# Sums of squares with 32 weight columns in four parts of the array, and a head's small columns read in place

## The chip, the cores and the metric

The kernel runs on all 8 cores of one Trainium2 chip. Each core takes two of the sixteen sequences and computes all heads for them; the cores don't talk to each other. The metric is the device time of the slowest core, in microseconds.

## The reference

For a hidden state x of shape (16, 256, 256), with xn = layernorm(x), the output is x + attention(xn) + ffn(xn).

Attention is a gated delta rule with 16 heads of width 128:

```
q, k, v = silu(causal conv of 4 taps(xn @ Wq, Wk, Wv))       # conv weights per channel
g = exp(-softplus(xn @ Wfa @ Wfb + dt_bias) * exp(A_log));   beta = sigmoid(xn @ Wb)
q = q / sqrt(sum(q*q) + 1e-6) * 128**-0.5;   k = k / sqrt(sum(k*k) + 1e-6)
per token:  S = S * g;  delta = (v - k S) * beta;  S = S + k delta;  o = q S
o = o / sqrt(mean(o*o) + 1e-6) * norm_w * sigmoid(xn @ Wga @ Wgb);   attention = o @ Wo
```

The ffn has ternary weights (1024 hidden columns) and is computed once for each core.

## The kernel before

A core has 512 tokens as NC = 4 chunks of 128. Channels lie on the partitions (128) and tokens on the free axis. The recurrence is solved in blocks: for the distances h = 1, 2, 4, ... 128, `level(u, h)` on TensorE multiplies the later halves with the earlier ones, `up(u, h)` on VectorE and GpSimd carries the gates one level on, and `inv_m`/`inv_t` invert the triangular blocks in 64x64 parts.

The order of the work is written out by hand, one list for each engine, with semaphores between them. `now(eng, u, names)` waits for a step of this head, `before` for the step of the head before, `older` for two heads before. `pipeline(step)` calls `step(a, b, c, d, e, p)` for each head: a is the head in its levels, b the one before it (in its inversion and output), c the next one (projections, convolutions, first level), d two before (its scaling), e two ahead (its weights). So in a turn each engine works on up to five heads.

What the change touches:

- `key_norms(u)` (PE, line 385): the sum of k*k over the 128 channels for each token. The squares `ksq` are the weights, 64 tokens at a time (`t0:t0 + H`), the moving side is SUMS = 4 columns of ones. The result of a half chunk lies on 64 partitions of bank bY. `chunk_halves()` gives 8 pieces, which alternate between partitions 0 to 63 and 64 to 127. It stands between `v_turn` (128x128 transposes) and `diagonal` (line 392, again 64 weight columns in the two halves). It waits for ksq_ok and cv3_q. VectorE's `norms` reads the sums.
- `out_norms(u)` (PE, line 532): the same for the squares of the output `osq`, in bS. It stands in a turn after `level(a, 2)` (line 422) and before `inv_t(b, 2)` (line 464, 64x64 parts), and waits for os_ok (GpSimd's `out_squares`, line 1448) and og_raw. VectorE's `out_norms` reads it.
- A float32 matmul shows in the trace as two records of LDWEIGHTS and two of MATMUL.
- `small_cols(u)` (POOL, line 1417): copies the 16 small columns of a head from `smalls[:, u.h, :]` into `sm`. It is the first instruction of GpSimd's `step`, ahead of `up(a, 2)`; before the pipeline it stands after `split(Unit(0), 0)`, behind a wait for decay_ok = 2. The columns are the taps of the three convolutions, dt_bias, and -exp(A_log), which ScalarE and VectorE make in `smalls` at the start (decay_ok 1 and 2).
- Those who read `sm`: `tap` (ACT, line 778), `gate_parts` (ACT, lines 783 and 784), `gate_out` (ACT, line 800), `conv` (DVE, line 1086).

Of the kernel before, what the change touches and what calls it, by code (L numbers as in the profile page):

```python
# [10 lines left out]
ALU = mybir.AluOpType  # L11
ACT = mybir.ActivationFunctionType
AX = mybir.AxisListType

P = 128
# [3 lines left out]
NC = TOK // P  # L19
# [7 lines left out]
SUMS = 4  # L27
SB = 32
H = P // 2
# [10 lines left out]
C_Q, C_K, C_V, C_DT, C_A = 0, 4, 8, 12, 13  # L40
# [6 lines left out]
K_OSC = K_SM + NLEV * SB  # L47
K_HALF = K_OSC + H
K_NHALF = K_HALF + NC
K_ONES = K_NHALF + NC  # L50
# [38 lines left out]
def build(nc, x_d, wh_d, wgb_d, sm_d, wfg_d, wb_d, wo_d, nw_d, wup_d, wgt_d, wdn_d, const_d, out_d):  # L89

    ctx = ExitStack()
    with ctx:
        def sb(name, shape, dt=F32):

            return ctx.enter_context(nc.sbuf_tensor(name, shape, dt))

        def bank(name):

            return ctx.enter_context(nc.psum_tensor(name, [P, 512], F32))

        cst = sb("cst", [P, K_COLS])
        smalls = sb("smalls", [P, HEADS, 16])
# [34 lines left out]
        def free_slots(h0, n):  # L137
# [6 lines left out]
        acc = sb("acc", [P, 3, TOK])  # L144
# [6 lines left out]
        whi = [sb(f"whi{p}", [P, WCOLS], F32R) for p in range(2)]  # L151
        wlo = [sb(f"wlo{p}", [P, WCOLS], F32R) for p in range(2)]
        wgb = sb("wgb", [P, P])
        sm = sb("sm", [P, 16])
        gbuf = sb("gbuf", [P, TOK])
        grel = sb("grel", [P, TOK])
        vv = sb("vv", [P, TOK])

        G = {1 << n: sb(f"G{1 << n}", [P, TOK >> n]) for n in range(7)}
        KQ = sb("KQ", [P, 2, TOK])  # L160
        KL = sb("KL", [P, TOK])
        ksq = sb("ksq", [P, TOK])
# [24 lines left out]
        osq = sb("osq", [P, TOK])  # L187
# [3 lines left out]
        bX, bY, bG, bA, bB, bT, bS, bM = [bank(f"bank{i}") for i in range(8)]  # L191
# [6 lines left out]
        S = {}  # L198
# [13 lines left out]
                      "kq16", "kq32", "kq64", "kq128", "ev0", "ev1", "ev2", "ev4", "ev8", "ev16", "ev32",  # L212
                      "k64_ok", "t1_ok", "t2_ok", "t4_ok", "t8_ok", "t16_ok", "t32_ok", "s1_ok", "s2_ok", "s4_ok", "s8_ok", "s16_ok", "s32_ok", "r_ok", "og_raw", "st_ok",
                      "og_ok"],
            "POOL": ["wh_lo", "sm_ok", "g_sum", "os_ok", "kl2", "kl4", "kl8", "kl16", "kl32", "kl64", "kl128", "nh_ok",
                     "mb0", "mb1", "mb2", "wo_ok", "rr_ok"],
        }

# [33 lines left out]
        def value(name, n):  # L252

            steps = next((f for f in COUNTED.values() if name in f), [name])
            return n * len(steps) + steps.index(name) + 1
# [3 lines left out]
        def now(eng, u, *names):  # L259

            for n in names:
                eng.wait_ge(S[n], value(n, u.n))

        def before(eng, u, *names):

            for n in names:
                if u.n > 0:
                    eng.wait_ge(S[n], value(n, u.n - 1))
# [16 lines left out]
        def constant_wait(eng):  # L285

            eng.wait_ge(S["const_in"], 32)
# [6 lines left out]
        def chunk_halves():  # L294

            return [(c, c * P + s * H, slice(s * H, (s + 1) * H)) for c in range(NC) for s in range(2)]

        def level64_part(f, k):

            return bB[f * H:(f + 1) * H, :].rearrange("p (b f k s) -> p b f k s", b=NB, f=2, k=2)[:, :, f, k, :]  # L300

        def conv_bank(u, i):

            return bfirst_v if u.h == 0 and i == 2 else bconv[i]
# [5 lines left out]
        def const(c0, n):  # L310

            return cst[:, c0:c0 + n]
# [37 lines left out]
        def _(pe):  # L350
            mm = nc.tensor.matmul
# [28 lines left out]
            def key_norms(u):  # L380


                now(pe, u, "ksq_ok", "cv3_q")
                for c, t0, rows in chunk_halves():
                    last = mm(bY[rows, (NC + c) * H:(NC + c) * H + SUMS], ksq[:, t0:t0 + H], const(K_ONES, SUMS), start=True, stop=True)
                last.then_inc(S["ssk_mm"], 1)

            def diagonal(u):
# [139 lines left out]
            def out_norms(u):  # L528

                now(pe, u, "os_ok", "og_raw")  # L530
                for c, t0, rows in chunk_halves():
                    last = mm(bS[rows, c * H:c * H + SUMS], osq[:, t0:t0 + H], const(K_OSC, SUMS), start=True, stop=True)
                last.then_inc(S["st_mm"], 1)

            def spread(u):
# [7 lines left out]
            def step(a, b, c, d, e, p):  # L543
# [43 lines left out]
                if c:  # L587
                    key_norms(c)
                    diagonal(c)
# [121 lines left out]
            gu, first = whole, Unit(0)  # L711
# [50 lines left out]
        def _(act):  # L762
            A = nc.scalar.activation
# [9 lines left out]
            def tap(u, n):  # L773

                i, c0 = {"k": (0, C_K), "q": (1, C_Q), "v": (2, C_V)}[n]
                now(act, u, "sm_ok", f"proj_{n}")
                before(act, u, f"silu_{n}")
                A(acc[:, i, :], conv_bank(u, i)[:, :], ACT.Copy, scale=sm[:, c0 + 3:c0 + 4]).then_inc(S[f"tap_{n}"], 1)  # L778

            def gate_parts(u):  # L780

                now(act, u, "sm_ok", "proj_g")
                A(grel[:, :], bG[:, :], ACT.Relu, bias=sm[:, C_DT:C_DT + 1])
                A(gbuf[:, :], bG[:, :], ACT.Abs, bias=sm[:, C_DT:C_DT + 1]).then_inc(S["g_read"], 1)

            def gate_exp(u):

# [8 lines left out]
            def gate_out(u):  # L796

                now(act, u, "g_sum")
                before(act, u, "kq1", "kq2", "kl2")
                A(G[1][:, :], gbuf[:, :], ACT.Exp, scale=sm[:, C_A:C_A + 1]).then_inc(S["g_ready"], 1)  # L800

            def silu(u, n):

# [251 lines left out]
            gu, first = whole, Unit(0)  # L1055
# [19 lines left out]
        def _(ve):  # L1075
            TT2 = nc.vector.tensor_tensor
            TS = nc.vector.tensor_scalar
            STT = nc.vector.scalar_tensor_tensor

            def conv(u, n, j):  # L1080

                i, c0 = {"k": (0, C_K), "q": (1, C_Q), "v": (2, C_V)}[n]
                now(ve, u, f"tap_{n}" if j == 1 else f"cv{j - 1}_{n}")
                a = acc[:, i, :].rearrange("p (b t) -> p b t", b=NB)[:, :, j:T]
                s = conv_bank(u, i)[:, :].rearrange("p (b t) -> p b t", b=NB)[:, :, 0:T - j]
                STT(a, s, sm[:, c0 + 3 - j:c0 + 4 - j], a, ALU.mult, ALU.add).then_inc(S[f"cv{j}_{n}"], 1)  # L1086

            def first(u):

# [291 lines left out]
            for t in (Tx, AQ[0], AQ[1]):  # L1381
                last = nc.vector.memset(t[:], 0.0)
# [27 lines left out]
        def _(gp):  # L1410
            GT = nc.gpsimd.tensor_tensor

            def small_cols(u):

                constant_wait(gp)
                before(gp, u, "cv3_k", "cv3_q", "cv3_v", "g_ready")
                nc.gpsimd.tensor_copy(sm[:, :], smalls[:, u.h, :]).then_inc(S["sm_ok"], 1)

            def up(u, h):

                if h == 1:
                    now(gp, u, "g_ready", "silu_k")
                    before(gp, u, "lv128_mm", "kq4", "kl4")
                else:
                    now(gp, u, f"lv{h}_mm", f"kl{h}")
                    if h < 64:
                        before(gp, u, f"kq{4 * h}", f"kl{4 * h}")
                if h < 64:
                    g2 = halves(G[h][:, :], 1)
                    GT(G[2 * h][:, :].unsqueeze(2), g2[:, :, 0, :], g2[:, :, 1, :], ALU.mult)  # L1430
                    o = halves(KL[:, :], h)[:, :, 0, :]
                    s = halves(kq[:, 0, :], h)[:, :, 0, :] if h == 1 else o
                    g = g2[:, :, 1, :].to_broadcast([P, TOK // (2 * h), h])
                else:
                    o = KL[:, :].rearrange("p (b f t) -> p b f t", b=NB, f=4)[:, :, 0, :]
                    s = o
                    g = G[64][:, :].rearrange("p (b f) -> p b f", b=NB)[:, :, 1:2].to_broadcast([P, NB, 64])
                GT(o, s, g, ALU.mult).then_inc(S[f"kl{2 * h}"], 1)  # L1438
# [17 lines left out]
            def scaled_masks(u, i):  # L1456

                now(gp, u, "b2_ok")
                before(gp, u, f"ev{LEVELS[2 * i + 1]}")
                for n in (2 * i, 2 * i + 1):  # L1460
                    last = GT(mb[:, n, :, :], const(K_SM + SB * n, SB).unsqueeze(1).to_broadcast([P, NC, SB]),  # L1461
                              b2n[:, :].unsqueeze(2).to_broadcast([P, NC, SB]), ALU.mult)
                last.then_inc(S[f"mb{i}"], 1)
# [12 lines left out]

            def step(a, b, c, d, e, p):

                if c:
                    small_cols(c)  # L1480
                up(a, 2)
                scaled_masks(a, 1)
                if d:
                    scales(d)
                spare(a.h, 2)
                up(a, 4)
                scaled_masks(a, 2)
                spare(a.h, 4)
                up(a, 8)
                if c and a.h > 0:  # L1490
                    gate_sum(c)
                spare(a.h, 8)
                norms(a)
                up(a, 16)
                spare(a.h, 16)
                output_weights(a)
                up(a, 32)
                spare(a.h, 32)
                if e:
                    split(e, p)  # L1500
                if c and a.h == 0:
                    gate_sum(c)
                up(a, 64)
                spare(a.h, 64)
                if c:
                    up(c, 1)
                    scaled_masks(c, 0)
                if b:
                    out_squares(b, 1 - p)
# [29 lines left out]
            first = Unit(0)  # L1539
            constant_wait(gp)  # L1540
            layer_rstd(whole)
            split(Unit(0), 0)
            gp.wait_ge(S["decay_ok"], 2)
            small_cols(first)
            gate_sum(first)
            split(Unit(1), 1)
            up(first, 1)
# [56 lines left out]
```

## Time and profile before

| | |
|---|---|
| median of 3 runs | 544.72 us (544.52 to 580.38) |
| the profiled execution | 545.28 us, span of its slowest core 543.4 us (cores 539.0 to 543.4) |
| mean granted TensorE clock of the cores | 0.981 to 0.991 |
| busy, slowest core | PE 499.0 us (92%), PEld 393.8 (72%), DVE 395.9 (73%), ACT 340.0 (63%), POOL 326.4 (60%) |
| shares of the chain that ended last | PE 78%, issue 9%, DVE 7%, DMA 3%, POOL 2% |

PE is TensorE's matmuls, PEld its weight loads, DVE VectorE, ACT ScalarE, POOL GpSimd. The span goes from a core's first instruction to its last; the device time has a little around it. The ends of matmuls are modelled, and a merged row's length runs from the first start to the last end, so spacing has to be worked out from the starts.

### The profile page before, as it was taken

The numbers are of one execution on the slowest core, as the hardware profiler recorded it, in microseconds if no ns is written. First come the engines' busy times: TensorE is split into PE (matmuls) and PEld (weight loads), VectorE is DVE, ScalarE is ACT, GpSimd is POOL, SyncE is SP. The second block draws the span as 40 slices with busy tenths as digits, with TensorE's granted clock in tenths as the row PEclk, the third lists the DMA queues.
The fourth block names the chain that finished last, engine by engine and source line by source line (L and its number), as shares of the span: only waits on it lengthen the run. The fifth ranks groups of instructions, "written<-read, shape, count | busy, mean of one in ns | idle before, by whom it ended". The sixth has DMA issues, their size and how long they took to land.

```text
span 543.4 us, 17471 instructions; the slowest of 8 cores (539.0 to 543.4 us)
## 1 busy us (share of the span) xinstructions
PE 499.0 (92%) x6738; PEld 393.8 (72%) x6738; DVE 395.9 (73%) x901; ACT 340.0 (63%) x701; POOL 326.4 (60%) x438
## 2 busy tenths in 40 slices
PE   1966687999999999999999999999999999999995
PEld 1555576777777777777777777777777777777774
DVE  5997775978787878787878787878787878643212
ACT  2455474677777777777777777777777776514120
POOL 2157594767676767676767676767676766551101
PEclk9988798999999999999999999999999999999999
DMA  7910001010101010101010101010101000000001
GB/s 233 310 41 2 0 2 35 7 37 7 36 8 36 8 36 6 38 7 35 8 36 7 37 6 37 8 35 8 37 6 36 7 3 8 1 2 6 1 2 40
DMA packets 6417, 16.51 MB, mean 30 GB/s; under 512 B 960, under 2 KB 3136, under 8 KB 5824
## 3 DMA queue, kind: packets, MB, share of 16 engines
q1 hardware_dynamic: 6336, 15.39, 9.0%
q8 instruction: 55, 0.90, 0.7%
q14 instruction: 26, 0.21, 0.1%
HBM read 14.86 MB, written 0.52 MB: 28 GB/s over the span
## 4 chain that ended last, share of the span: by engine, by line
PE 78%; issue 9%; DVE 7%; DMA 3%; POOL 2%; SPq 1%; ACT 0%; POOLq 0%; DVEq 0%; ACTq 0%
PE bank L422 10%; PE bank L448 9%; PE bank L464 8%; PE bank L356 7%; PE bank L358 4%; PE bank L357 4%; PE bank L439 3%; PE bank L526 3%; DMA slots<-wdn_dram 3%; PE bank L685 3%; PE bank L539 3%; PE bank L466 2%; PE bank L514 2%; PE bank L431 2%; PE bank L474 2%
## 5 line engine op out<-in xcount | busy, mean ns | idle before, releaser
L1430 POOL TENSOR_TENSOR G<-G 128x256 f32<-128x256 f32 (+2 forms) x96 | 66.3, 691 | 82.3 <-PE bank L422 58.9
L1086 DVE SCALAR_TENSOR_TENSOR acc<-bank,sm,acc 128x510 f32<-128x510 f32 x144 | 106.4, 739 | 12.3 <-ACT acc L778 11.1
L1122 DVE TENSOR_TENSOR KQ<-KQ,G 128x512 f32<-128x512 f32 (+1 forms) x112 | 77.0, 688 | 32.7 <-PE bank L431 20.6
L1438 POOL TENSOR_TENSOR KL<-KL,G 128x256 f32<-128x256 f32 x96 | 69.7, 726 | 5.0 <-PE bank L431 5.0
L448 PEld LDWEIGHTS bank<-Tm,L 64*64 64x64 f32 x1280 | 43.9, 134 | 33.3 <-issue 31.7
L844 ACT ACTIVATE M<-bank 128x256 f32<-128x256 f32 x80 | 30.3, 379 | 57.5 <-PE bank L448 57.1
L1461 POOL TENSOR_TENSOR mb<-cst,b2n 128x128 f32<-128x128 f32 x96 | 48.8, 527 | 19.5 <-DVE b2n L1109 19.5
L464 PE MATMUL bank<-M,Tt 64*64 64x64 f32 x1152 | 59.6, 224 | 0.2 <-issue 0.2
L422 PE MATMUL bank<-KQ,KL 128*64 128x64 f32 x1280 | 55.3, 229 | 2.8 <-POOL KL L1438 1.7
L1448 POOL TENSOR_TENSOR osq<-osq,qsq 128x512 f32<-128x512 f32 x16 | 20.6, 1285 | 61.6 <-ACT osq L909 61.6
L448 PE MATMUL bank<-Tm,L 64*64 64x64 f32 x1280 | 54.5, 224 | 1.0
L422 PEld LDWEIGHTS bank<-KQ,KL 128*64 128x64 f32 x1280 | 44.3, 138 | 14.4 <-issue 10.3
L464 PEld LDWEIGHTS bank<-M,Tt 64*64 64x64 f32 x1152 | 47.2, 134 | 8.6 <-issue 3.7
L356 PE MATMUL bank<-xh,whi 128*128 128x512 f32 x96 | 48.2, 502 | 1.6 <-DVE acc L1086 1.6
L1169 DVE TENSOR_TENSOR Tm<-bank,Tm 128x128 f32<-128x128 f32 (+1 forms) x80 | 23.0, 287 | 33.1 <-PE bank L464 23.0
L778 ACT ACTIVATE acc<-bank,sm 128x512 f32<-128x512 f32 x48 | 33.0, 687 | 19.3 <-issue 15.4
L357 PE MATMUL bank<-xl,whi 128*128 128x512 f32 x96 | 38.7, 403 | 0.0
L1475 POOL TENSOR_TENSOR wlo<-wraw,whi 128x896 fp32r<-128x896 f32 x16 | 33.8, 2110 | 7.8 <-ACT whi L915 7.8
L358 PE MATMUL bank<-xh,wlo 128*128 128x512 f32 x96 | 38.3, 398 | 0.0
L896 ACT ACTIVATE U<-bank,b 128x128 f32<-128x128 f32 x64 | 20.0, 364 | 25.6 <-PE bank L506 20.5
L685 PE MATMUL bank<-wo,OG 128*128 128x256 f32 x128 | 34.9, 396 | 0.8 <-DVE OG L1200 0.8
L1142 DVE COPY_PREDICATED AQc<-cst,bank 128x128 f32<-128x128 uint32 x96 | 31.9, 332 | 0.0
(154 smaller groups left out, 1196.1 us busy)
## 6 DMA issues: line engine op xcount, KB each, us to landing
wraw<-wh_dram SPq DMA_DIRECT2D x16, 448.0 KB, 3.4
wo<-wo_dram SPq DMA_DIRECT2D x1, 2048.0 KB, 20.4
slots<-wup_dram SPq DMA_DIRECT2D x1, 1024.0 KB, 10.5
slots<-wgt_dram SPq DMA_DIRECT2D x1, 1024.0 KB, 13.3
slots<-wdn_dram SPq DMA_DIRECT2D x1, 1024.0 KB, 15.8
wgb<-wgb_dram SPq DMA_DIRECT2D x16, 64.0 KB, 1.8
xt<-x_dram SPq DMA_DIRECT2D x1, 512.0 KB, 4.6
out_dram<-xt SPq DMA_DIRECT2D x2, 256.0 KB, 2.1
```

The source lines that it names most:

```text
L356: mm(bnk[:, :], whi[p][:, cols], hi, start=first, stop=False)
L357: mm(bnk[:, :], whi[p][:, cols], lo, start=False, stop=False)
L358: return mm(bnk[:, :], wlo[p][:, cols], hi, start=False, stop=last)
L422: last = mm(bnk[rows, c * H:(c + 1) * H].rearrange("p (k n h) -> p k n h", k=2, h=h), left[:, t0:t0 + H], right, start=True, stop=True)
L448: last = mm(bM[rows, c * H:(c + 1) * H], L[p][rows, LEVELS.index(h), c, :], Tm[rows, c, :], start=True, stop=True)
L464: last = mm(bT[rows, c * H:(c + 1) * H], Tt[rows, c, :], M[rows, c, :], start=True, stop=True)
L685: last = mm(out_cols(out_bank, c), OG[:, u.h, c * P:(c + 1) * P], wo[:, u.h, :], start=(u.h == 0 and c % 2 == 0), stop=(u.h == HEADS - 1 a ...
L1086: STT(a, s, sm[:, c0 + 3 - j:c0 + 4 - j], a, ALU.mult, ALU.add).then_inc(S[f"cv{j}_{n}"], 1)
L1122: TT2(o, o, g, ALU.mult).then_inc(S[f"kq{2 * h}"], 1)
L1430: GT(G[2 * h][:, :].unsqueeze(2), g2[:, :, 0, :], g2[:, :, 1, :], ALU.mult)
L1438: GT(o, s, g, ALU.mult).then_inc(S[f"kl{2 * h}"], 1)
L1461: last = GT(mb[:, n, :, :], const(K_SM + SB * n, SB).unsqueeze(1).to_broadcast([P, NC, SB]), b2n[:, :].unsqueeze(2).to_broadcast([P, NC, S ...
```

## The change

`key_norms` and `out_norms` go over quarters of a chunk: 16 matmuls with 32 weight columns (SB = 32), whose results lie in turn on partitions 0 to 31, 32 to 63, 64 to 95 and 96 to 127. The tile `sm`, its semaphore and GpSimd's copy go; ScalarE and VectorE read their columns in `smalls`. `gate_out` of head 0 waits for decay_ok itself.

```diff
+        def quarters():
+
+            return [(c, c * P + q * SB, slice(q * SB, (q + 1) * SB)) for c in range(NC) for q in range(P // SB)]
...
 key_norms:
                 now(pe, u, "ksq_ok", "cv3_q")
-                for c, t0, rows in chunk_halves():
-                    last = mm(bY[rows, (NC + c) * H:(NC + c) * H + SUMS], ksq[:, t0:t0 + H], const(K_ONES, SUMS), start=True, stop=True)
+                for c, t0, rows in quarters():
+                    last = mm(bY[rows, (NC + c) * H:(NC + c) * H + SUMS], ksq[:, t0:t0 + SB], const(K_ONES, SUMS), start=True, stop=True)
...
 out_norms:
                 now(pe, u, "os_ok", "og_raw")
-                for c, t0, rows in chunk_halves():
-                    last = mm(bS[rows, c * H:c * H + SUMS], osq[:, t0:t0 + H], const(K_OSC, SUMS), start=True, stop=True)
+                for c, t0, rows in quarters():
+                    last = mm(bS[rows, c * H:c * H + SUMS], osq[:, t0:t0 + SB], const(K_OSC, SUMS), start=True, stop=True)
...
 tap:
-                now(act, u, "sm_ok", f"proj_{n}")
+                now(act, u, f"proj_{n}")
-                A(acc[:, i, :], conv_bank(u, i)[:, :], ACT.Copy, scale=sm[:, c0 + 3:c0 + 4]).then_inc(S[f"tap_{n}"], 1)
+                A(acc[:, i, :], conv_bank(u, i)[:, :], ACT.Copy, scale=smalls[:, u.h, c0 + 3:c0 + 4]).then_inc(S[f"tap_{n}"], 1)
 gate_parts:
-                now(act, u, "sm_ok", "proj_g")
+                now(act, u, "proj_g")
 (its two instructions, and conv on VectorE, read smalls[:, u.h, ...] in the same way)
 gate_out:
                 now(act, u, "g_sum")
+                if u.h == 0:
+                    act.wait_ge(S["decay_ok"], 2)
...
-            def small_cols(u):
-
-                constant_wait(gp)
-                before(gp, u, "cv3_k", "cv3_q", "cv3_v", "g_ready")
-                nc.gpsimd.tensor_copy(sm[:, :], smalls[:, u.h, :]).then_inc(S["sm_ok"], 1)
...
 GpSimd's step:
-                if c:
-                    small_cols(c)
                 up(a, 2)
...
             split(Unit(0), 0)
-            gp.wait_ge(S["decay_ok"], 2)
-            small_cols(first)
             gate_sum(first)
```

## Rows read from the trace of the kernel before

**Rows 1.** The page: busy time by engine, and TensorE's granted clock in 40 slices.
```profile
PE 499.0 (92%) x6738; PEld 393.8 (72%) x6738; DVE 395.9 (73%) x901; ACT 340.0 (63%) x701; POOL 326.4 (60%) x438
...
PEclk9988798999999999999999999999999999999999
```

**Rows 2.** Windows of one head: length, busy us (instructions) by engine, clock, DMA.
```profile
255.35:282.42 27.07, 26.67 (x401) 21.07 (x399) 21.74 (x53) 20.04 (x41) 19.01 (x27) 1.00 0.07 22
```

**Rows 3.** Waits from 150 to 480 us: us in total, times, longest.
```profile
DVE KQ L1122 <- PE bank L431: 14.3, 12, 1.2
...
PE bank L439 <- DVE KQ L1122: 3.1, 10, 0.3
...
PE bank L514 <- ACT U L896: 0.7, 1, 0.7
```

**Rows 4.** The chain that ended last, 247 to 275 us: start, us, what.
```profile
248.81 0.56 PE bank L385 x16
249.37 0.52 PE bank L392 x16
...
256.24 0.56 PE bank L532 x16
256.80 0.61 PE bank L464 x16
```

**Rows 5.** Timeline of PE, four short windows: start, us, what, parts and shapes.
```profile
244.82 0.51 PE L474 MATMUL bank<-Tm,LT 64*64 64x64 f32 x6
...
248.82 0.50 PE L385 MATMUL bank<-cst,ksq 128*64 128x4 f32 x12
...
248.74 0.23 PE L385 MATMUL bank<-cst,ksq 128*64 128x4 f32 x2
...
22.78 1.60 PE L625 MATMUL bank<-wb,xn 128*128 128x16 f32 x13
```

**Rows 6.** Timeline of PE in `inv_t` at h = 32.
```profile
242.71 0.24 PE L464 MATMUL bank<-M,Tt 64*64 64x64 f32 x1
242.73 0.27 PE L466 MATMUL bank<-Tt,M 64*64 64x64 f32 x1
242.79 0.22 PE L464 MATMUL bank<-M,Tt 64*64 64x64 f32 x1
```

**Rows 7.** Timelines of POOL, PE and ACT around `out_norms` of a turn.
```profile
254.83 1.29 POOL L1448 TENSOR_TENSOR osq<-osq,qsq 128x512 f32<-128x512 f32 x1 [2.06 <-ACT osq L909]
256.06 0.19 POOL L1417 COPY sm<-smalls 128x16 f32<-128x16 f32 x1
...
257.21 0.74 POOL L1438 TENSOR_TENSOR KL<-KL,G 128x256 f32<-128x256 f32 x1
...
256.17 0.64 PE L532 MATMUL bank<-cst,osq 128*64 128x4 f32 x16
...
257.92 0.39 PE L358 MATMUL bank<-xh,wlo 128*128 128x512 f32 x1
...
258.85 0.69 PE L422 MATMUL bank<-KQ,KL 128*64 128x64 f32 x16
...
256.29 0.69 ACT L783 ACTIVATE grel<-bank,sm 128x512 f32<-128x512 f32 x1 [1.13 <-POOL sm L1417]
...
257.57 1.28 ACT L767 ACT_TABLE_LOAD   x1
258.87 0.69 ACT L778 ACTIVATE acc<-bank,sm 128x512 f32<-128x512 f32 x1
```

**Rows 8.** The chain that ended last, near the first `key_norms`.
```profile
36.02 1.22 DVE KQ L1092
```

**Rows 9.** Timelines of DVE and ACT at the start.
```profile
10.76 0.18 DVE L1386 TENSOR_SCALAR smalls<-smalls 128x16 f32<-128x16 f32 x1
...
19.84 0.69 ACT L778 ACTIVATE acc<-bank,sm 128x512 f32<-128x512 f32 x1 [1.26 <-PE bank L358]
...
27.40 0.72 ACT L800 ACTIVATE G<-gbuf,sm 128x512 f32<-128x512 f32 x1 [0.34 <-POOL gbuf L1443]
```

More of the change, by code:

```diff
@@ L153, in build @@
         wgb = sb("wgb", [P, P])
-        sm = sb("sm", [P, 16])
         gbuf = sb("gbuf", [P, TOK])
@@ L214, in build @@
                       "og_ok"],
-            "POOL": ["wh_lo", "sm_ok", "g_sum", "os_ok", "kl2", "kl4", "kl8", "kl16", "kl32", "kl64", "kl128", "nh_ok",
+            "POOL": ["wh_lo", "g_sum", "os_ok", "kl2", "kl4", "kl8", "kl16", "kl32", "kl64", "kl128", "nh_ok",
                      "mb0", "mb1", "mb2", "wo_ok", "rr_ok"],
@@ L775, in tap @@
                 i, c0 = {"k": (0, C_K), "q": (1, C_Q), "v": (2, C_V)}[n]
-                now(act, u, "sm_ok", f"proj_{n}")
+                now(act, u, f"proj_{n}")
                 before(act, u, f"silu_{n}")
-                A(acc[:, i, :], conv_bank(u, i)[:, :], ACT.Copy, scale=sm[:, c0 + 3:c0 + 4]).then_inc(S[f"tap_{n}"], 1)
+                A(acc[:, i, :], conv_bank(u, i)[:, :], ACT.Copy, scale=smalls[:, u.h, c0 + 3:c0 + 4]).then_inc(S[f"tap_{n}"], 1)
             def gate_parts(u):
-                now(act, u, "sm_ok", "proj_g")
-                A(grel[:, :], bG[:, :], ACT.Relu, bias=sm[:, C_DT:C_DT + 1])
-                A(gbuf[:, :], bG[:, :], ACT.Abs, bias=sm[:, C_DT:C_DT + 1]).then_inc(S["g_read"], 1)
+                now(act, u, "proj_g")
+                A(grel[:, :], bG[:, :], ACT.Relu, bias=smalls[:, u.h, C_DT:C_DT + 1])
+                A(gbuf[:, :], bG[:, :], ACT.Abs, bias=smalls[:, u.h, C_DT:C_DT + 1]).then_inc(S["g_read"], 1)
             def gate_exp(u):
@@ L798, in gate_out @@
                 now(act, u, "g_sum")
+                if u.h == 0:
+                    act.wait_ge(S["decay_ok"], 2)
                 before(act, u, "kq1", "kq2", "kl2")
-                A(G[1][:, :], gbuf[:, :], ACT.Exp, scale=sm[:, C_A:C_A + 1]).then_inc(S["g_ready"], 1)
+                A(G[1][:, :], gbuf[:, :], ACT.Exp, scale=smalls[:, u.h, C_A:C_A + 1]).then_inc(S["g_ready"], 1)
             def silu(u, n):
@@ L1085, in conv @@
                 s = conv_bank(u, i)[:, :].rearrange("p (b t) -> p b t", b=NB)[:, :, 0:T - j]
-                STT(a, s, sm[:, c0 + 3 - j:c0 + 4 - j], a, ALU.mult, ALU.add).then_inc(S[f"cv{j}_{n}"], 1)
+                STT(a, s, smalls[:, u.h, c0 + 3 - j:c0 + 4 - j], a, ALU.mult, ALU.add).then_inc(S[f"cv{j}_{n}"], 1)
             def first(u):
```

## The prediction

> **What bounds the kernel now.** I read the page first: TensorE is busy for 92% of the span against 73% for VectorE, 63% for ScalarE and 60% for GpSimd, and its granted clock is at its full level but for the start [rows 1]. Busy shares are averages, so I next cut the middle of the run into stretches of one head. Six in a row take 27.07 us each, with TensorE busy for 26.7, at a clock of 1.00 [rows 2]. The waits of TensorE say the same: over 330 us, or 12 heads, it waited 3.1 us for VectorE at `level128`, 0.7 us for ScalarE once, and for little else [rows 3]. So the loop over the heads is bound by the rate at which TensorE gets through its own list, and what counts is how long a block of matmuls holds it. That the chain of waits shows: a block of 8 float32 matmuls of one head has 16 records there (two per matmul) and holds the chain for 0.52 to 0.62 us [rows 4]. The two blocks that are changed, `key_norms` (line 385) and `out_norms` (line 532), hold it for 0.56 us each, 16 times in the run.
>
> **What a record costs.** The price of the new blocks isn't in the trace, since no matmul of before has 32 weight columns. I work it out from the spacing of starts within a block: the length of a merged row less the duration of its last record, by the number of steps. Line 474 works in one part of the array alone, 64 weight columns and 64 moving ones: (0.51 - 0.22) / 5 = 58 ns a record [rows 5]. Line 385 has 64 weight columns and 4 moving ones, in two parts: 12 records, six pairs, (0.50 - 0.20) / 5 = 60 ns a pair [rows 5]. The two records of a pair start together [rows 5], so the two parts work side by side, and 4 moving columns are no faster than 64: the weights set the pace. Line 625, with 128 weight columns and 16 moving ones, has (1.60 - 0.26) / 12 = 111 ns a record [rows 5]. From 59 to 111 ns for 64 more weight columns is 0.8 ns a column with some 7 ns fixed, so my estimate for 32 weight columns is 59 - 26 = 33 ns a record in its part, if the line goes on straight below 64.
>
> **Part 1, four parts.** Each changed block gets 16 matmuls, 32 records, instead of 8 and 16. With two parts it takes 8 rounds of 59 ns = 0.47 us and 0.1 us around it. With four parts that really work side by side it is 32 / 4 = 8 rounds of 33 ns = 0.26 us: a saving of 0.21 us. This is the best end. It needs a record of the fourth part to be taken ahead of the second record of the first. At h = 32, a record of line 466 starts 0.02 us after one of line 464 and ahead of the next one [rows 6], so records do overtake between parts; across four parts no row shows it. The other end is the rate at which records reach the array. The trace shows single pairs together, but never a long stretch with more than one record in 59 / 2 = 29 ns. If 29 ns is a limit of delivery and not of the weights, 32 records take 0.94 us: a loss of 0.47 us a block. I take a value near the good end, since all three spacings follow the weight columns and two records at a time do start together, but not the end itself, since 64 instructions in 0.26 us is one in 4 ns where 14.6 is what the trace shows sustained. I put the saving at 0.15 us a block.
>
> **The change of layout.** Between blocks with different parts the chain has more than between equal ones: `diagonal`, after `key_norms` with the same parts, takes 0.52 us, while a block of 16 records with as many weight and moving columns that follows another layout takes 0.61 [rows 4]. After the change `diagonal` follows a block of four parts, so it gets this 0.10 us. `out_norms` stands between `level` at h = 2 (two parts over all rows) and `inv_t` (64x64 parts): the step out of it is there already; the step into it is new. It is hidden: `out_norms` waits for GpSimd's sum of squares, which ends at 254.83 + 1.29 = 256.12, and it starts at 256.17 [rows 7]. I take 0, and 0.10 for the upper bound.
>
> The Trainium skill ("TensorEngine Tiling (Array Packing)", section Key Properties) says that changing the tiling mode drains the engine; by that rule there is a step to pay at each change, and the trace agrees, with 0.10 us [rows 4].
>
> **Part 2, the copy on GpSimd.** It takes 0.19 us on GpSimd a head, and `gate_parts` on ScalarE waits 1.13 us for it [rows 7]. None of that is TensorE's. In its place ScalarE starts 1.1 us earlier; the table load ends at 257.57 + 1.28 = 258.85 and the tap of the keys starts at 258.87 behind it [rows 7]. Then it will wait for the projection, whose last matmul ends at 257.92 + 0.39 = 258.31 [rows 7], so the tap gains 0.5 us and so do the convolutions on VectorE. GpSimd's `up(a, 2)` comes at least the 0.19 us earlier, and its `kl4` was ready at 257.95 already, where `level` at h = 4 starts at 258.85 [rows 7]. All of it is slack. TensorE's own remaining wait, at `level128`, hangs on VectorE's `up(a, 64)` behind `level64`, which this does not touch. The only thing of GpSimd that TensorE waits for is the sum of squares at `out_norms`, and that waits for ScalarE's square of the output, behind the last matmul of `output`; no copy stands ahead of it in the queue. So I take 0. Reading a column of `smalls` in place of `sm` changes no size. The added wait of `gate_out` for `decay_ok` in head 0 is over at 10.94, and the instruction runs at 27.40 [rows 9]; nothing queued behind it notices. The first tap, at 19.84, waited for TensorE and not for a copy [rows 9], so the start gains nothing.
>
> **The sum.** A head: 2 x -0.15 + 0.10 = -0.20 us. Of the 16 heads the first `key_norms` lies in the start, where VectorE is the chain [rows 8], and one more block or so lies where the tail has waits of its own; I count 15 of each: -3.0 us. The profiled execution took 545.28 us (span 543.4), so 542.3; the median of the runs shown is 0.56 lower, 544.72, and gives **541.8 us**. With all 0.21 us in both blocks it is 15 x -0.32 = -4.8 us, 539.9; with 0.05 us saved in each, it is level, 544.7. What a measurement of this kernel can tell from no change is about 2%, 11 us.
>
> **The rivals.**
> - Four parts bring nothing. Either 32 weight columns cost a record as much as 64 (a floor under the line that I drew straight), or only two parts work at a time, as when a fourth record can't overtake. The first gives blocks as long as now, plus 0.10 to 0.20 us of layout: +1.5 to +3 us. The second gives 16 rounds of 33 ns = 0.53 us, +0.06 a block and the layout: 15 x 0.22 to 0.32 = +3.3 to +4.8 us. Together 546.2 to 549.5. For it: nothing in the trace has gone below 58 ns in one part. Against it: only 7 of the 59 ns are left as fixed when 111 and 59 are laid on a line, so a floor near 58 would be a coincidence.
> - The records themselves are the limit (slower). At 29 ns a head gains 2 x 0.47 + 0.10 to 0.20 = 1.04 to 1.14 us, or +16 to +17 us: 561. It begins to cost where 32 records need more than the 0.47 us of now, at 15 ns each, and passes 2% where a head loses 11 / 15 = 0.73 us, at 24 ns each. For it: no sustained stretch is faster than 29 ns. Against: that 29 is exactly half of the 58 ns that one part alone shows with half as many records, so the weights explain it without a second limit.
> - The copy was worth something. If TensorE's wait for VectorE at `level128` (0.3 us a head [rows 3]) vanishes since VectorE's queue runs earlier, 15 x 0.3 = 4.5 us come on top: 537.3. Against: VectorE itself sits idle 14.3 / 12 = 1.2 us ahead of that instruction, for TensorE's line 431 [rows 3].
>
> The Trainium skill ("TensorEngine Tiling (Array Packing)", section Instruction Overhead) speaks for the slower rival: a matmul costs some 60 cycles whatever it streams, and one should not take a tiling factor from a dimension that is already small. At 2.4 GHz that is 25 ns a record, 32 of them 0.80 us; the sum by it would be 15 x (2 x 0.33 + 0.10) = +11 us, 556. The pairs that start together in two parts [rows 5] speak against such a cost between parts; the mean of 29 ns doesn't decide it.
>
> **How the numbers follow.** Saving as worked out, 539.5 to 544.7: 0.42. Four parts bring nothing, 545 to 549.5: 0.28. Records are the limit, 555 to 562: 0.17. The copy counts, 536 to 539: 0.08. Something larger on either side: 0.02 faster, 0.03 slower. The range goes from 537.0 to 556.5, which leaves out the far end of the slower rival and the outer cases. Faster by over 2% (under 533.8) needs more than both blocks can give but for their whole length: 0.02. Slower by over 2% (over 555.6): 0.19. Within: 0.79.
>
> **What would show it.** The chain of waits in the loop: `key_norms` and `out_norms` at about 0.4 us each instead of 0.56, `diagonal` at 0.62 instead of 0.52, and a head at 26.9 us. The spacing of starts at 32 columns tells the cases apart: groups of four some 33 ns apart (as worked out), groups of four 58 ns apart or of two 33 ns apart (nothing gained), single records 25 to 29 ns apart (slower). ScalarE's relu has no more wait for GpSimd, and TensorE's waits stay as they are. I am wrong if 32 weight columns don't come cheaper than 64, or if 64 instructions in a row can't be delivered in 0.4 us.

## The result, and the profile after

The changed kernel takes **541.25 us** (median; 540.47 to 541.56), against 544.7 before: a ratio of 0.9936, 95% interval 0.9916 to 0.9955. That is 3.5 us, clear of zero and inside the 2% within which I called it the same; the forecast was 541.8. Some executions of every kernel are slow ones, in which cores of one die or of both ran at a lower granted clock and the time was some per cent longer; medians, ratios and comparisons here leave them out.

The page of the slowest core, to be laid beside [rows 1]: 512 more pairs of records on TensorE, and 4.3 us less of busy time.

```profile
PE 494.7 (92%) x7250; PEld 389.0 (72%) x7250; DVE 394.2 (73%) x901; ACT 339.6 (63%) x701; POOL 323.4 (60%) x422
...
PEclk9978798999999999999999999999999999999999
```

A window of one head (length, then busy us and instructions of PE, PEld, DVE, ACT, POOL, then clock and DMA). A head takes 26.78 us where it took 27.07 [rows 2]. TensorE has 0.29 us less to do, and the idle time in a head is the same 0.40 us: the work it lost is the gain, and no wait came in its place.

```profile
253.20:279.98 26.78, 26.38 (x432) 20.75 (x431) 21.59 (x53) 20.00 (x42) 18.88 (x26) 1.00 0.07 22
```

The chain that ended last, same turn as [rows 4] (start, us, what). `key_norms` (now line 388) and `out_norms` (535) went from 0.56 to 0.37 us each, `diagonal` (395) from 0.52 to 0.61: 2 x -0.19 + 0.09 = -0.29 us. The block behind `out_norms` (467) stayed at 0.61.

```profile
246.89 0.37 PE bank L388 x32
247.26 0.61 PE bank L395 x16
...
254.22 0.37 PE bank L535 x32
254.60 0.61 PE bank L467 x16
```

The timeline of PE in three short windows of `key_norms`, beside [rows 5]. Four records start together, in the time from 246.82 to 246.86. Then 27 records take (0.38 - 0.17) / 26 = 8 ns from start to start, so four parts have a round of 32 ns; the forecast from the line through 64 and 128 columns was 33.

```profile
246.82 0.21 PE L388 MATMUL bank<-cst,ksq 128*32 128x4 f32 x4
...
246.88 0.38 PE L388 MATMUL bank<-cst,ksq 128*32 128x4 f32 x27
...
246.82 0.43 PE L388 MATMUL bank<-cst,ksq 128*32 128x4 f32 x32
```

The timeline of ACT and POOL around `out_norms`, beside [rows 7]. The relu no longer waits for GpSimd. The tap of the keys comes behind a wait of 0.54 us for the projection (line 361), no longer straight behind the table load. GpSimd's `up(a, 2)` waits 0.21 us for `level` now. All of this moved, and none of it is seen in TensorE's list.

```profile
253.04 0.68 ACT L786 ACTIVATE grel<-bank,smalls 128x512 f32<-128x512 f32 x1
253.61 0.69 ACT L787 ACTIVATE gbuf<-bank,smalls 128x512 f32<-128x512 f32 x1
254.32 1.28 ACT L770 ACT_TABLE_LOAD   x1
256.14 0.69 ACT L781 ACTIVATE acc<-bank,smalls 128x512 f32<-128x512 f32 x1 [0.54 <-PE bank L361]
...
252.81 1.30 POOL L1447 TENSOR_TENSOR osq<-osq,qsq 128x512 f32<-128x512 f32 x1 [2.06 <-ACT osq L914]
254.32 0.91 POOL L1429 TENSOR_TENSOR G<-G 128x128 f32<-128x128 f32 x1 [0.21 <-PE bank L425]
```

The waits of PE from 150 to 480 us (us in total, times, longest), beside [rows 3]; the first line here is one more of before. "issue" means that the engine waited for nothing that the profile shows. Ahead of `level128` (line 439, now 442) TensorE stood idle 12 times for 3.6 us in all, before and after: the same.

```profile
PE bank L439 <- issue: 0.5, 2, 0.3
...
PE bank L442 <- DVE KQ L1127: 2.8, 9, 0.3
PE bank L442 <- issue: 0.8, 3, 0.3
PE bank L517 <- ACT U L901: 0.7, 1, 0.7
```

For the experiments I took the length of a head as the spacing of VectorE's reciprocal in `norms`, which runs once a head, over the 13 heads from the third to the last, on each core. It is 27.06 to 27.09 us before and 26.77 to 26.78 after, on all cores. It tells a tenth of a microsecond apart, where the run as a whole can't: the slowest core is picked by the turns before them, and there the cores of one and the same run (here that of the kernel before) differ by some 4 us (the reciprocal of the second head lies between 86.4 and 90.9 us).

### The profile page after: what moved, and what is told of

Same layout as the page of the kernel before. It is cut to its first block, busy times and chain, and to the rows that moved or that the text cites. A ratio compares the mean times of both kernels' runs of the same rounds, so it can differ in the third digit from the quotient of the medians.

```text
span 538.6 us, 18430 instructions; the slowest of 8 cores (534.7 to 538.6 us)
## 1 busy us (share of the span) xinstructions
PE 494.7 (92%) x7250; PEld 389.0 (72%) x7250; DVE 394.2 (73%) x901; ACT 339.6 (63%) x701; POOL 323.4 (60%) x422
## 4 chain that ended last, share of the span: by engine, by line
PE 78%; issue 9%; DVE 7%; DMA 3%; POOL 2%; SPq 1%; ACT 0%; POOLq 0%; DVEq 0%; ACTq 0%
PE bank L425 11%; PE bank L451 9%; PE bank L467 8%; PE bank L359 7%; PE bank L361 4%; PE bank L360 4%; PE bank L442 3%; PE bank L529 3%; DMA slots<-wdn_dram 3%; PE bank L688 3%; PE bank L542 3%; PE bank L469 2%; PE bank L517 2%; PE bank L434 2%; PE bank L477 2%
## 5 line engine op out<-in xcount | busy, mean ns | idle before, releaser
L1429 POOL TENSOR_TENSOR G<-G 128x256 f32<-128x256 f32 (+2 forms) x96 | 72.0, 750 | 83.0 <-PE bank L425 60.7
L1091 DVE SCALAR_TENSOR_TENSOR acc<-bank,smalls,acc 128x510 f32<-128x510 f32 x144 | 106.5, 740 | 5.5 <-ACT acc L781 4.2
L1127 DVE TENSOR_TENSOR KQ<-KQ,G 128x512 f32<-128x512 f32 (+1 forms) x112 | 74.6, 666 | 32.6 <-PE bank L434 20.6
L1460 POOL TENSOR_TENSOR mb<-cst,b2n 128x128 f32<-128x128 f32 x96 | 42.9, 466 | 19.4 <-DVE b2n L1114 19.4
L781 ACT ACTIVATE acc<-bank,smalls 128x512 f32<-128x512 f32 x48 | 32.9, 686 | 32.7 <-PE bank L361 32.2
```

The costliest lines, as they stand in the source:

```text
L1091: STT(a, s, smalls[:, u.h, c0 + 3 - j:c0 + 4 - j], a, ALU.mult, ALU.add).then_inc(S[f"cv{j}_{n}"], 1)
L1127: TT2(o, o, g, ALU.mult).then_inc(S[f"kq{2 * h}"], 1)
```

## The experiments

All ratios are to the kernel before on the same chip. Times are medians.

**1. Which part made the gain.** Two kernels with one half of the change each.

`sums_only`: before, with

```diff
-for c, t0, rows in chunk_halves():   (64 weight columns)
+for c, t0, rows in quarters():       (32)     in key_norms and out_norms; sm and its copy stay
```

> The kernel before, with the two sums of squares in quarters and nothing else: the copy on GpSimd stays. Theory (weights set the pace, the copy is off TensorE's path): the whole gain is here, a head at 26.77 to 26.79 us in place of 27.08, and 540.5 to 541.5 us, ratio 0.993. Rival (the copy's earlier ScalarE carries a part of it): the ratio stays at 0.995 or above and a head at 26.85 or more.

Measured: 541.12 us, ratio 0.9930 (0.9916 to 0.9944), a head at 26.78 to 26.79 on every core. Its ACT timeline still has the wait for the copy:

```profile
254.80 0.69 ACT L787 ACTIVATE grel<-bank,sm 128x512 f32<-128x512 f32 x1 [1.13 <-POOL sm L1421]
```

`copy_only`: after, with both sums back in halves.

```diff
-for c, t0, rows in quarters():
+for c, t0, rows in chunk_halves():
```

> The change without its quarters: the copy goes, both sums of squares stay in halves. Theory: no change, a head at 27.07 us, 544.7 us, ratio 0.999 to 1.001, though ScalarE's relu no longer waits 1.1 us for GpSimd. Rival: 543.5 or less, ratio 0.998 or less, with a head under 27.0.

Measured: 544.61 us, ratio 0.9995 (0.9987 to 1.0004), a head at 27.08 to 27.09. So all of the gain is the quarters, and taking away the copy that kept ScalarE waiting 1.1 us a head was worth nothing.

**2. What the two blocks are worth.** `keys_only`: after, with only `out_norms` back in halves.

> The changed kernel with out_norms back in halves, so only key_norms is in quarters. Theory (0.19 us saved in the block, 0.10 us given back by the change of layout ahead of diagonal): a head at 26.98 us, 0.09 to 0.10 less than before, 543.2 us, ratio 0.997. Rival (each block is worth the same half of the gain): a head at 26.92, 542.3 us, ratio 0.9955.

Measured: 543.88 us, ratio 0.9984 (0.9972 to 0.9996), a head at 26.97 to 27.03 on the mean (most take 26.97; one, on five of the cores, is 0.3 to 0.6 us longer). The chain has

```profile
245.25 0.37 PE bank L388 x32
245.62 0.61 PE bank L395 x16
252.59 0.57 PE bank L535 x16
```

The two blocks are not worth the same: `key_norms` gives 0.09 to 0.10 us a head net of what `diagonal` gives back, `out_norms` the other 0.2.

**3. Do records overtake, and how far?** `part_by_part`: after, with another order of the 16 matmuls.

```diff
-for c in range(NC) for q in range(P // SB)]
+for q in range(P // SB) for c in range(NC)]
```

> The changed kernel with the order of the 16 matmuls turned: the four chunks of one part follow each other, then the next part, in both blocks. The work is the same. If records overtake each other over any distance, the four parts still work side by side: 541 us. If none overtakes, 32 records follow each other at 32 ns: 1.0 us a block, a head at 28.1, 560 us. My own guess is that a record is taken ahead of some 16 others and no more, so that two parts work at a time: 16 rounds of 32 ns = 0.5 us and 0.1 around, +0.25 us a block, 548 to 549 us.

Measured: 556.58 us, ratio 1.0211 (1.0192 to 1.0229), a head at 27.65. The timeline of PE has the block at

```profile
250.75 0.88 PE L388 MATMUL bank<-cst,ksq 128*32 128x4 f32 x32
```

or (0.88 - 0.17) / 31 = 23 ns a record, against 8. At 32 ns a record in a part that is 1.4 parts at work on the mean: the next part's first record starts 0.15 us into the block, ahead of three records of the part before, but never do all four parts work together. The same work in the wrong order makes the change a loss, larger than its gain.

`pairs_in_order`: after, with two chunks of a part ahead of two of the next.

```diff
-for c in range(NC) for q in range(P // SB)]
+for c2 in (0, 2) for q in range(P // SB) for c in (c2, c2 + 1)]
```

> The changed kernel with the 16 matmuls of both blocks in another order: two chunks of a part follow each other, then two of the next part. If a record is started ahead of at most three that still wait for their parts (what the starts in part_by_part suggest), a block takes 0.38 to 0.40 us from first to last start in place of 0.26, so some 0.12 us more in each, a head at 27.0 us, 544.5 us. If it may pass two only: 0.48 us, 0.21 more, a head at 27.2, 547.5 us. If it may pass seven or more: no change, 541 us.

Measured: 541.18 us, ratio 0.9928 (0.9910 to 0.9946), a head at 26.84 to 26.85: 0.035 us a block more than in the changed kernel, not 0.12.

```profile
247.20 0.47 PE L388 MATMUL bank<-cst,ksq 128*32 128x4 f32 x32
```

(0.47 - 0.17) / 31 = 10 ns a record. My rule of three records passed was made up from the starts of `part_by_part` and doesn't hold. What decides how far a record is taken ahead stays open; that the reach covers two matmuls of a part nearly in full and four badly is what is shown.

**4. Is the rate good over a longer stretch?** `sums_twice`: after, each sum done twice, with the same result.

```diff
-for c, t0, rows in quarters():
+for c, t0, rows in quarters() * 2:
```

> The changed kernel with each of the two sums of squares done twice over, 64 records in a block (the second writes the same values). Theory (the weights set the pace also over a long stretch): 8 more rounds of 32 ns, +0.25 us a block, a head at 27.28 us, 548.5 us, ratio 1.007. Rival (the block of 32 was only fast since its instructions lay in the queue already, and delivery is slower than 8 ns a record): the second half has wider gaps; at 9.4 ns an instruction, 19 ns a record, +0.6 us a block, a head at 28.0 us, 559 us.

Measured: 560.02 us, ratio 1.0271 (1.0251 to 1.0292). Neither theory: the time is near the rival's 559 and the mean head, 27.95, near its 28.0, but not for its reason, so that is chance. The block is what I expected of the weights, (0.72 - 0.17) / 63 = 9 ns a record (timeline of PE), and its second half is no slower than its first:

```profile
253.68 0.72 PE L388 MATMUL bank<-cst,ksq 128*32 128x4 f32 x64
```

and 21 of the 104 heads (13 on each of eight cores) take 27.33 to 27.35 us. But the mean is 27.95 and single heads take up to 30.4: TensorE stands still behind the blocks, in `level` (line 425) and `solve_x` (501), 39 times for over 0.35 us between 120 and 455 us, waiting for nothing that the profile shows. Waits of PE on core 6, 120 to 455 us:

```profile
PE bank L425 <- issue: 4.7, 7, 1.0
PE bank L442 <- DVE KQ L1127: 3.4, 11, 0.3
PE bank L501 <- issue: 1.0, 2, 0.7
```

**5. A version that goes on in this direction.** `diagonal` makes 64x64 products of which only each token with itself is used. `diagonal_too`:

```diff
 diagonal:
-for c, t0, rows in chunk_halves():
-    last = mm(bY[rows, c * H:(c + 1) * H], kq[:, 0, t0:t0 + H], kq[:, 1, t0:t0 + H], ...)
+for c, t0, rows in quarters():
+    c0 = c * H + rows.start % H
+    last = mm(bY[rows, c0:c0 + SB], kq[:, 0, t0:t0 + SB], kq[:, 1, t0:t0 + SB], ...)
```

> The changed kernel, and diagonal goes over the same quarters with 32 weight and 32 moving columns (only the products of a token with itself are used behind it; the two off-diagonal quarters of each 64x64 block keep what the bank held and are multiplied by zero). Theory: it follows key_norms without a change of layout and takes 8 rounds of 32 ns, 0.25 to 0.27 us in the chain in place of 0.62; a head at 26.43 us, 536 us, ratio 0.984. Rival 1 (the 0.10 us ahead of diagonal are not the change of layout): 0.36 us, 26.53, 537.5 us. Rival 2 (32 moving columns hold a record longer than 4 do): 0.5 us or more, 26.65 or more, 539 us.

Measured: 538.89 us, ratio 0.9882 (0.9866 to 0.9899). Most heads take 26.46 to 26.51, between the theory (26.43) and rival 1 (26.53), and the chain shows `diagonal` (line 396) at 0.31 (some of its records lie outside the chain):

```profile
244.68 0.36 PE bank L388 x32
245.04 0.31 PE bank L396 x25
245.35 0.64 PE bank L502 x4
```

The starts of the records decide it. From the last record of `key_norms` to the first of `diagonal` it is 12 ns here, 102 ns in the changed kernel and 52 ns before: without a change of layout there is no step, so rival 1 is out. Rival 2 is out as well: the 32 records with 32 moving columns start within 0.27 us, as those with 4 do in 0.26.

But at two places in the loop heads take longer, by 0.5 to 3.1 us, one of them or both on every core. On core 6 the chain and the timeline show the longest: TensorE stops between the first and the second record of `level` for 1.57 us.

```profile
297.26 0.64 PE bank L502 x4
297.90 0.20 PE bank L426
298.10 1.57 issue
299.67 0.70 PE bank L426 x14
...
299.67 0.70 PE L426 MATMUL bank<-KQ,kq 128*64 128x64 f32 x15 [1.57 <-issue]
```

No semaphore stands between two records of one block. In the DMA view of the 1.6 us from 296.0 to 297.6, just ahead of it, a 16 KB packet of an instruction queue (q8) starts behind the packets of the head's weights (q1), which had loaded the engines up to nine tenths:

```profile
q1 hardware_dynamic: 87, 0.25, 42.6%
q8 instruction: 1, 0.02, 3.7%
```

By the packets' own times the weights end at 297.32, and the 16 KB go from 297.32 to 298.27. TensorE goes on 1.40 us after that, at 299.67. This stop costs more than its length: 0.9 us after it the granted clock falls to half, from 2.4 to 1.2 GHz, for 3.4 us (300.55 to 303.96). The two together make up the 3.1 us of this head.

`levels_too`: the same, and `level` at h = 1 to 16.

```diff
 level:
+small = h <= SB // 2 and not (u.h == 0 and h == 1)
+size = SB if small else H
-for c, t0, rows in chunk_halves():
-    right = halves(KQ[:, :, t0:t0 + H], h)[:, :, :, 1, :]
+for c, t0, rows in quarters() if small else chunk_halves():
+    right = halves(KQ[:, :, t0:t0 + size], h)[:, :, :, 1, :]
+    n0, n = rows.start % H // (2 * h), size // (2 * h)
     (output columns n0:n0 + n of the same block, left[:, t0:t0 + size])
```

> As diagonal_too, and level at h = 1, 2, 4, 8 and 16 in quarters as well, with 32 weight and 32 moving columns (pairs of tokens up to 16 apart lie within a quarter; what is left out is masked behind it). Theory: each of the five blocks goes from 0.62 to 0.37 to 0.41 us in the chain, a head to 25.3 to 25.5 us and the run to 520 to 522 us, if TensorE stays the bound. Rival (the levels hang on VectorE's and GpSimd's carrying of the gates, and TensorE waits there instead): the blocks shrink, but TensorE waits at line 425 or behind it, a head at 26 us or more, 529 us or more.

Measured: 538.23 us, ratio 0.9866 (0.9849 to 0.9883). The blocks shrink to 0.39 us, but a head without a stall takes 26.31, just 0.16 less than in `diagonal_too`, where five blocks have 5 x 0.23 = 1.15 us less to do. The rival was right about the heads. In such a head (core 7) TensorE is busy for 25.28 us of 26.32, so it is idle for 1.04 us where it was 0.40. It waits 0.17 us at `out_norms` (line 539) for GpSimd's sum of squares, which waits for ScalarE's square of the output and so for TensorE's own output matmuls; two levels in the later part have a gap of 0.13 or 0.14 us behind them, and the block after such a gap holds the chain for 0.68 us, not 0.61. The first line is the window, the next three are waits in it (us in total, times, longest), the last three are of the chain:

```profile
268.00:294.32 26.32, 25.28 (x528) 19.58 (x527) 21.83 (x53) 19.99 (x42) 18.88 (x26) 1.00 0.08 23
...
POOL osq L1451 <- ACT osq L918: 2.0, 1, 2.0
...
ACT osq L918 <- PE bank L523: 0.5, 1, 0.5
...
PE bank L539 <- POOL osq L1451: 0.2, 1, 0.2
...
285.99 0.39 PE bank L429 x32
286.37 0.14 issue
286.52 0.68 PE bank L471 x16
```

And the run has 21 stops of over 0.35 us on its eight cores, so that the mean head is 26.57.

**6. Are the stalls the fetch of instructions, held up by the weights' transfer?** The three kernels of 4 and 5, and the changed kernel as a control, with the head's 448 KB of weights loaded some 6 us later, behind the output matmuls of the turn:

```diff
 load_w:
     before(sp, u, "wh_lo")
+    if u.n > 4:
+        now(sp, Unit(u.n - 4), "o_mm")
```

> diagonal_too with one more wait on the DMA queue: the 448 KB of head weights are loaded after the output matmuls of the turn, some 6 us later, where TensorE has no block of 64 records in a row; ScalarE needs them 4 us or more after they land. In diagonal_too most heads took 26.47 us, but two or three took 0.5 to 3.1 us more, with TensorE idle in the middle of a block with nothing to wait for, while a 16 KB packet of the instruction queue was in flight beside the weights. Theory (the fetch of TensorE's instructions was held up by the weights' transfer): no idle time of that kind is left, every head takes 26.46 to 26.50, 536 to 536.5 us, ratio 0.984. Rival (128 instructions in 0.65 us are too many for the fetch whatever else is transferred): the stalls stay, 539 us, ratio 0.988.

Measured: 537.96 us, ratio 0.9863 (0.9845 to 0.9880). No idle time of that kind over 0.35 us is left in any of the eight cores' middle stretch; most heads take 26.45 to 26.52 and a few 26.65 to 26.97. The mean head goes from 26.62 to 26.49 us. Core 6, waits of PE from 120 to 455 us, before and after the later load:

```profile
PE bank L443 <- DVE KQ L1128: 3.4, 11, 0.3
PE bank L426 <- issue: 2.0, 2, 1.6
```

```profile
PE bank L445 <- DVE KQ L1130: 3.4, 11, 0.3
PE bank L445 <- issue: 0.5, 2, 0.3
```

The whole run came to 538.0, not 536 to 536.5: its interval and that of `diagonal_too` overlap, so the heads show the effect and the total doesn't.

> sums_twice (which had heads of 27.34 us, and others with up to 3 us more) with the same later load. Theory (fetch behind the weights): the stalls go or are few, 27.35 us a head, 549 us, ratio 1.008. Rival (the fetch can't keep up with dense blocks): 556 us or more.

Measured: 552.25 us in the profiled execution, 550.71 at best, between the theory's 549 and the rival's 556; no ratio can be given. The mean head goes from 27.95 to 27.48 us, with one stall of 0.54 us and one of 0.38 in eight cores where there had been some forty over 0.35. Heads 0.2 to 0.9 us over 27.34 remain.

> levels_too with the same later load. Theory (fetch behind the weights): its heads without a stall took 26.31 us, so all do now: 533.5 to 534.5 us, ratio 0.979. The levels' 0.23 us each stay lost to GpSimd's sum of squares ahead of out_norms and to 0.14 us gaps behind the levels. Rival (the fetch can't keep up): 537 us or more.

Measured: 533.51, 534.05, 540.26 and 543.66 us, ratio 0.983 with a wide interval, 0.9758 to 0.9901. The two lower times are what the theory expected. In the other two, cores 2 and 3 had a granted clock of 0.93 to 0.94 on the mean. In the profiled one of them, 540.26, it was 0.81 from 66 to 187 us, with heads of up to 28.9 us, while on the other six cores most heads take 26.3 us; one stop, of 0.51 us, is left. That it is faster than before is shown, by how much is not.

> The changed kernel with the later load of the head weights and nothing else, as a control. Theory (the later load only takes away stalls of instruction fetch, and the changed kernel has none): no change to it, 26.78 us a head, 541.2 us, ratio 0.993. Rival (the later load is worth something of its own, so that part of what diagonal_later_load and levels_later_load gained is not the stalls): a head under 26.7 or a ratio of 0.991 or less.

Measured: 540.02 us, ratio 0.9911 (0.9896 to 0.9926), a head at 26.77 to 26.78. The later load does nothing to the loop of a kernel without stalls. The ratio is 0.0025 lower than that of the changed kernel itself, just short of what I had set for the rival; since every head is as long as before, that lies in the start, the tail or between runs: on the mean of all cores the two kernels are only 0.4 us apart (536.9 and 537.3 us).

So the large stalls depend on the load of the weights, and come only where TensorE works through more instructions in a short time than in the changed kernel. The packets of the traces bear the fetch out, in three ways.

- They go with TensorE's instructions. On core 3, from 120 to 455 us, q8 has 40, 44, 45, 48 and 53 packets in before, after, `diagonal_too`, `sums_twice` and `levels_too`, some 250 more of TensorE's records for each packet more, while the other instruction queue (q14) stays at 17 to 19.
- They end just ahead of TensorE's return. In each of the 74 stops of over 0.35 us (120 to 455 us, the five kernels that have any) TensorE goes on 1.2 to 1.8 us after the end of a q8 packet.
- The weights delay them. At the tenth head of `diagonal_too` the seven cores that stop see this packet start 1.1 to 2.0 us ahead of VectorE's reciprocal, and the later it starts, the longer the stop (0.74 to 1.57 us); on the core that doesn't stop it starts 5.2 us ahead. With the later load it starts 2.9 to 5.4 us ahead on all eight, and none stops.

What lies between a packet's end and TensorE's return isn't shown. Ten of the 74 stops, of 0.35 to 0.54 us, come 7 to 8 us after the last packet of the weights, so these don't need the transfer, and the small excess that is left isn't explained.

## Why the prediction was right, point by point

- **What bounds the kernel.** Right: TensorE's list. `copy_only` (0.9995) and `sums_only` (0.9930) show it from both sides: a wait of 1.1 us on ScalarE taken away changes no head, 0.29 us less in TensorE's list shortens every head by as much.
- **Price of a record.** The line through 64 and 128 weight columns held at 32: 33 ns forecast, 32 measured. With 4 moving columns, and in `diagonal_too` with 32, the weights set the pace of a part also at this size.
- **Saving of a block.** The term that was mis-sized. I took 0.15 us for fear of delivery; it is 0.19 (0.56 to 0.37 in the chain), close to the best end of 0.21. The 64 instructions of a block are taken in 0.26 us.
- **Change of layout.** 0.10 us ahead of `diagonal` forecast, 0.09 measured; none at `out_norms`, where the block before stays at 0.62 and the one behind at 0.61. In `diagonal_too`, without a change of layout, the step from record to record at this place is 12 ns in place of 102. By the Trainium skill ("TensorEngine Tiling (Array Packing)", section Key Properties) a change of mode drains the engine; the trace agrees with a step at each change, 102 ns against 12. Into `out_norms` it is 0.14 to 0.15 us before and 0.15 to 0.17 after, so there nearly all of it was paid already, in the wait for GpSimd's sum of squares.
- **The copy.** Right at zero. Its slack also came out as worked out: the tap starts 0.5 us earlier against the projection and waits for it.
- **The sum.** -0.20 us a head forecast, -0.30 measured, over the 13 heads -3.9 us; the tail behind them is 0.45 us shorter on seven of the eight cores, 75.4 in place of 75.8. That makes 4.4 us. The mean of all cores goes from 541.4 us (21 executions) to 537.3 (4), so 4.1 us of it are seen there; the medians, which take the slowest core alone, show 3.5. The start is as long as before on the mean of the cores (88.5 and 88.7 us to the second reciprocal) but varies by more than that among them, and the eighth core has a tail of 78.2 us, with a granted clock of 0.50 for 6.8 us of it, which no core of the kernel before shows. The forecast of 541.8 (544.72 - 3.0 is 541.7) is closer than its terms: the loop's gain was taken too small by a third, the slowest core shows less than the whole gain, and the two misses offset each other. That is luck. With the measured 0.29 us in place of 0.20, the same sum gives 540.4.
- **The rivals.** Four parts do work side by side, all of them where the order alternates between them: `part_by_part` is the rival "four parts bring nothing" made true, and is slower than before. The limit of records at 25 to 29 ns is out: they start 8 ns apart. The Trainium skill ("TensorEngine Tiling (Array Packing)", section Instruction Overhead) counts some 60 cycles a matmul and warns against a tiling factor from a dimension that is small already. The trace does not agree that the parts share such a cost, which at 25 ns a record was the estimate of 0.80 us a block: 32 records start 8 ns apart, in 0.26 us. Within one part a record takes 32 ns, so there the trace doesn't speak against it. The third rival, a gain from the copy, is out by `copy_only`.
- **What I didn't foresee.** The delivery that I feared does limit, one step on, as far as the packets tell. It doesn't slow the records down; it shows as single stops of 0.35 to 1.65 us, and twice the granted clock fell behind one.

## What to carry to other kernels

When matmuls have few moving columns, count weight columns times records in each part of the array, and spread the pieces so that consecutive matmuls go to different parts; the same pieces in another order can cost more than the split brings. A wait of 1.1 us on an engine off the path is worth nothing, and a block on the engine that is the path is worth what the chain says, less what its neighbours give back. As the list on that engine gets denser, compare heads one by one: a mean hides whether every head is slower or three have a hole.

## What the runs showed of the hardware that I had not expected

- A float32 record with 32 weight columns costs its part 32 ns (58 with 64, 111 with 128), and with four parts in turn TensorE starts one record in 8 to 9 ns for as long as 64 records.
- The order of matmuls decides how many parts work: 8 ns a record in turn, 10 with two matmuls of a part in a row, 23 with four.
- Between blocks of the same parts the next record starts 12 ns on with 32 weight columns; between blocks of two parts with 64 columns it is 52 ns, and from four parts to two 102 ns.
- TensorE can stand idle for up to 1.65 us in the middle of a block with nothing to wait for, once there is a run of 64 records with little work in each, and goes on 1.2 to 1.8 us after a 16 KB packet of the instruction queue has ended. A 448 KB load moved by 6 us takes nearly all of these stops away (39 to 2 in `sums_twice`, 11 to 0 in `diagonal_too`).
- Behind the longest stop of `diagonal_too` (1.57 us) the granted clock fell from 2.4 to 1.2 GHz for 3.4 us, and once in `sums_twice` behind one of 1.43 us; these two stops cost about twice their length. Behind another of 1.65 us it did not fall.
